# One pair of states of the scan read out by TensorE from turned states, and all decay products made by GpSimd

**Profile.** The page is one execution under the profiler, slowest core; times in us unless marked ns, Lnnn a source line. Parts: engine busy times, 40 slices in busy tenths (PEclk is TensorE's granted clock), DMA queues, the critical chain, the costliest instruction groups (busy, mean ns, idle before and its releaser), DMA issues. The chain is left out here.

```text
span 1563.4 us, 30596 instructions
## 1 busy us (share of the span) xinstructions
PE 1136.9 (73%) x6868; PEld 711.3 (45%) x6868; DVE 1311.1 (84%) x6998; ACT 674.7 (43%) x1834; POOL 894.5 (57%) x1520
## 2 busy tenths in 40 slices
PE   4679895587787768788777777777777777455553
PEld 2134332233233323335677667676777665233221
DVE  5645566999999999955888888888888886999996
ACT  3522395545455454414333333333333334454531
POOL 1000021999999999943656566665656563354555
PEclk9879997979888887998555555555555556676655
DMA  3035324205012040046000000000000000000000
GB/s 99 8 100 180 96 62 82 40 0 108 0 40 69 1 108 1 0 105 93 3 7 0 7 0 7 0 7 0 7 7 0 7 0 8 2 5 6 6 6 8
DMA packets 89289, 50.01 MB, mean 32 GB/s; under 512 B 58686, under 2 KB 74544, under 8 KB 89008
## 3 DMA queue, kind: packets, MB, share of 16 engines
q1 hardware_dynamic: 89224, 49.35, 13.9%
HBM read 44.61 MB, written 4.46 MB: 31 GB/s over the span
## 5 line engine op out<-in xcount | busy, mean ns | idle before, releaser
L2617 DVE TENSOR_TENSOR_SCAN ls_st<-ls_a,ls_carry,ls_b_ps 128x512 f32<-128x512 f32 x192 | 234.8, 1266 | 7.3 <-ACT ls_a L2531 7.3
L2438 POOL TENSOR_TENSOR ls_qs<-ls_st,l1s_qq 128x1024 f32<-128x1024 f32 x96 | 225.2, 2357 | 18.5 <-PE ls_y_ps L2477 13.9
L2477 PE MATMUL ls_y_ps<-ls_qs,top_ident 128*128 128x512 f32 x384 | 187.3, 636 | 9.2 <-POOL ls_qs L2438 9.2
L1967 ACT ACTIVATE tc_wb<-tc_state_ps 128x34 f32<-128x34 f32 x257 | 51.4, 200 | 323.7 <-PE tc_state_ps L1955 323.0
L2531 ACT ACTIVATE ls_a<-ls_a 128x1024 f32<-128x1024 f32 x96 | 101.1, 1057 | 171.8 <-POOL ls_a L2425 128.3
L2425 POOL TENSOR_TENSOR ls_a<-ls_sig,ls_nk 128x1024 f32<-128x1024 f32 x72 | 169.3, 2351 | 5.8 <-ACT ls_nk L2516 5.8
L1955 PE MATMUL tc_state_ps<-l1t_grad,l1t_up 128*64 128x17 f32 x1024 | 164.2, 268 | 0.0
L1955 PEld LDWEIGHTS tc_state_ps<-l1t_grad,l1t_up 128*64 128x64 f32 x1024 | 153.6, 227 | 0.0
L1943 PE MATMUL tc_p_ps<-tc_wb,l1t_ab 128*64 128x17 f32 x512 | 93.3, 263 | 75.5 <-DVE tc_wb L2043 72.9
L1803 POOL COPY l1t_raw<-l1t_kT 128x32 f32 (+1 forms) x65 | 13.8, 212 | 215.7 <-PE tc_state_ps L1955 215.7
L2477 PEld LDWEIGHTS ls_y_ps<-ls_qs,top_ident 128*128 128x128 f32 x384 | 81.2, 214 | 121.2 <-issue 102.4
(11 more groups left out here) (435 smaller groups left out, 3452.0 us busy)
## 6 DMA issues: line engine op xcount, KB each, us to landing
moe_share<-comb_scratch SPq DMA_DIRECT2D x64, 128.0 KB, 2.8
l1s_kk<-k_scratch SPq DMA_DIRECT2D x32, 256.0 KB, 7.4
l1s_qq<-q_scratch SPq DMA_DIRECT2D x32, 256.0 KB, 8.1
l_moe_w<-in_moe_w SPq DMA_DIRECT2D x34, 192.0 KB, 2.5
turned_scratch<-l1t_token SPq DMA_DIRECT2D x8, 256.0 KB, 3.7
l1t_rows<-turned_scratch SPq DMA_DIRECT2D x8, 256.0 KB, 5.3
emb_ids_i<-in_ids SPq DMA_DIRECT2D x1, 1024.0 KB, 4.9
l1t_raw<-in_cos SPq DMA_DIRECT2D x4, 256.0 KB, 3.6
```

Of the source, the lines that this page charges most:

```text
L2438: nc.gpsimd.tensor_tensor(qs[n % QS][:], st[n % ST][:], qq[:, 2 * p:2 * p + 2, :], ALU.mult).then_inc(S["qs_ready"], 1)
L2477: mm = nc.tensor.matmul(y_ps[:], ident[:], qs[n % QS][:, j, :], start=False, stop=(p == PAIRS_N - 1 and j == 1))
L2617: V.tensor_tensor_scan(st[n % ST][:, j, :], a_[p][:, j, :], b_ps[:, j, :], carry[:, k % NT, 2 * p + j:2 * p + j + 1], ALU.mult, ALU.add).t ...
```

**Starting point.**

| | before |
|---|---|
| median of three runs | 1566.35 us |
| the profiled execution's own time, and its span | 1565.22 us, 1563.4 us |
| granted TensorE clock, mean of the span | 0.701 |
| VectorE, ScalarE, GpSimd, TensorE busy over the span | 1311.1, 674.7, 894.5, 1136.9 us |
| starts of the first and the last of the 192 scans | 268.5 and 670.2 us |
| L2598, decay product on VectorE | 24 x 1219 ns |
| L2425, decay product on GpSimd | 72 x 2351 ns |
| L2516, copy of 128x512 out of PSUM by ScalarE | 592 ns |
| L2537, carry of two columns by ScalarE | 0.19 us each |

**Task.**

```python
def longhorn_scan(xc, dtv, k, q, dt_b, Dp):
    def step(S, inp):
        x_t, dt_t, k_t, q_t = inp
        d = jax.nn.sigmoid(dt_t + dt_b)
        k2 = k_t * k_t
        d = d / (1.0 + d * jnp.sum(k2, -1, keepdims=True))
        S = S * (1.0 - d[:, :, None] * k2[:, None, :]) + (d * x_t)[:, :, None] * k_t[:, None, :]
        y_t = jnp.einsum('bdn,bn->bd', S, q_t) + Dp * x_t
        return (S, y_t)
    ...
y = longhorn_scan(xc, dtv, k, q, dt_head_b, D_param)
y = y * jax.nn.silu(z)
h_red = y @ reduce_w.T
```

**Modification.** Pair 1 (`TURNED`) is no longer multiplied by GpSimd. TensorE transposes its two states in blocks of 128 tokens into the feed buffer in PSUM, ScalarE copies them to SBUF, and TensorE multiplies them with diagonal matrices made of the query's row, which GpSimd makes once per chunk. GpSimd makes the decay products of all four pairs; VectorE makes none. The gated y is written over the gate's own buffer.

```diff
@@ gpsimd
+                def make_diagonals(c):
+                    pool.wait_ge(qq_loaded[TURNED], 32 * (c + 1))
+                    if c:
+                        pool.wait_ge(S["turned_added"], c * NT)
+                    for j in range(2):
+                        i_ = nc.gpsimd.tensor_tensor(q_diag[:, j], qq[:, 2 * TURNED + j, :].rearrange("p (x t) -> p x t", t=D),
+                                                     ident[:].unsqueeze(1).broadcast_to([D, NCH, D]), ALU.mult)
+                    i_.then_inc(S["q_diag_ready"], 1)
...
+                make_a(0)
                 make_a(1)
                 for n in range(N):
                     k, p = n // PAIRS_N, n % PAIRS_N
-                    if p != 2 and n + 2 < N:
+                    if n + 2 < N:
                         make_a(n + 2)
...
+                    if p != TURNED:
+                        multiply(n)
+                    elif k % NT == 0:
+                        make_diagonals(k // NT)
@@ tensor
+                def turn_states(n):
+                    k = n // PAIRS_N
+                    for j in range(2):
+                        feed = turn_at[k] - 1 + j
+                        pe.wait_ge(S["st_ready"], 2 * n + j + 1)
+                        if feed > 2:
+                            pe.wait_ge(S["taken"], feed - 2)
+                        for x in range(NCH):
+                            mm = nc.tensor.transpose(feed_ps[:, feed % 2, x * D:x * D + D], st[n % ST][:, j, x * D:x * D + D], ident[:])
+                        mm.then_inc(S["fed"], 1)
+
+                def add_turned(k):
+                    pe.wait_ge(S["q_diag_ready"], k // NT + 1)
+                    for j in range(2):
+                        pe.wait_ge(S["taken"], turn_at[k] - 1 + j)
+                        for x in range(NCH):
+                            mm = nc.tensor.matmul(y_ps[:, x * D:x * D + D], st_turned[:, j, x, :], q_diag[:, j, x, :], start=False,
+                                                  stop=False, skip_group_check=True)
+                    mm.then_inc(S["turned_added"], 1)
 
                 def read_out(n):
                     k, p = n // PAIRS_N, n % PAIRS_N
...
+                    if p == TURNED:
+                        turn_states(n)
+                        return
+                    pe.wait_ge(S["qs_ready"], product(n) + 1)
...
+                    if p == TURNED + 1:
+                        add_turned(k)
@@ scalar
+                def keep_turned(k):
+                    if k:
+                        act.wait_ge(S["turned_added"], k)
+                    for j in range(2):
+                        act.wait_ge(S["fed"], turn_at[k] - 1 + j)
+                        nc.scalar.activation(flat(st_turned[:, j]), feed_ps[:, (turn_at[k] - 1 + j) % 2, :],
+                                             ACT.Copy).then_inc(S["taken"], 1)
...
+                    if p == TURNED + 1:
+                        keep_turned(k)
                     if n + 1 < N and p == PAIRS_N - 1:
                         add_one(n + 1)
@@ vector
                     if n >= ST:
-                        dve.wait_ge(S["qs_ready"], n - ST + 1)
+                        if (n - ST) % PAIRS_N == TURNED:
+                            dve.wait_ge(S["fed"], turn_at[(n - ST) // PAIRS_N])
+                        else:
+                            dve.wait_ge(S["qs_ready"], product(n - ST) + 1)
                         dve.wait_ge(S["carry_ready"], n - ST + 1)
...
-                    if k:
-                        dve.wait_ge(S["red_ready"], k)
-                    V.tensor_tensor(yg[:], y_ps[:], zg[k % 2][:], ALU.mult).then_inc(S["yg_ready"], 1)
+                    V.tensor_tensor(zg[k % 2][:], y_ps[:], zg[k % 2][:], ALU.mult).then_inc(S["yg_ready"], 1)
...
-                make_a(0)
                 make_dx(0)
                 for n in range(N):
                     k, p = n // PAIRS_N, n % PAIRS_N
                     make_b(n, 0)
                     make_b(n, 1)
                     if p == PAIRS_N - 1 and k + 1 < TILES:
-                        make_a(n + 1)
                         make_dx(k + 1)
```

More of the change, by code:

```diff
@@ L2350, in longhorn_scan @@
     ST, QS = 3, 3
-    POOL_A = PAIRS_N - 1
+    TURNED = 1
     with Scope(nc, "ls") as s:
@@ L2362, in longhorn_scan @@
         carry = s.sb("carry", [D, NT, NS])
-        yg = s.sb("yg", [D, CH])
+        q_diag, st_turned = (s.sb(x, [D, 2, NCH, D]) for x in ("q_diag", "st_turned"))
         feed_ps = s.ps("feed", [D, 2, CH])
@@ L2370, in longhorn_scan @@
         S = {n: s.sem(n) for n in (
-            "zero_carry fed taken dt_ready sig_ready gate_ready dx_ready dve_a_ready pool_a_ready "
-            "a1_ready b_ready st_ready carry_ready qs_ready y_ready yg_ready red_ready red_stored").split()}
+            "zero_carry fed taken dt_ready sig_ready gate_ready dx_ready a_ready "
+            "a1_ready b_ready st_ready carry_ready qs_ready q_diag_ready y_ready turned_added yg_ready red_ready red_stored").split()}
         flat = lambda ap: ap.rearrange("p a b -> p (a b)")
@@ L2382, in refills @@
             return out
-        row_at, z_at, feeds = {}, {}, 0
+        product = lambda n: n // PAIRS_N * (PAIRS_N - 1) + n % PAIRS_N - (n % PAIRS_N > TURNED)
+        row_at, z_at, turn_at, feeds = {}, {}, {}, 0
         for p in range(PAIRS_N):
@@ L2395, in longhorn_scan @@
                 z_at[n // PAIRS_N] = feeds
+            if n % PAIRS_N == TURNED + 1:
+                feeds += 2
+                turn_at[n // PAIRS_N] = feeds
         with nc.Block() as block:
@@ L2409, in _ @@
                         fetch_keys(sp, broadcast, c, p)
-                        sp.wait_ge(S["qs_ready"], n + 1)
+                        if p == TURNED:
+                            sp.wait_ge(S["q_diag_ready"], c)
+                        else:
+                            sp.wait_ge(S["qs_ready"], product(n) + 1)
                         fetch_queries(sp, broadcast, c, p)
@@ L2425, in make_a, with multiply @@
                     nc.gpsimd.tensor_tensor(a_[p][:], wide(sig[k % 2][:]), nk2[:, 2 * p:2 * p + 2, :],
-                                            ALU.mult).then_inc(S["pool_a_ready"], 1)
+                                            ALU.mult).then_inc(S["a_ready"], 1)
+                def make_diagonals(c):
[6 more added lines that the diff above has]
+                    i_.then_inc(S["q_diag_ready"], 1)
+                def multiply(n):
+                    k, p, m = n // PAIRS_N, n % PAIRS_N, product(n)
+                    pool.wait_ge(S["st_ready"], 2 * n + 2)
+                    if k % NT == 0:
+                        pool.wait_ge(qq_loaded[p], 32 * (k // NT + 1))
+                    if m >= QS:
+                        pool.wait_ge(S["y_ready"], m - QS + 1)
+                    nc.gpsimd.tensor_tensor(qs[m % QS][:], st[n % ST][:], qq[:, 2 * p:2 * p + 2, :],
+                                            ALU.mult).then_inc(S["qs_ready"], 1)
+                make_a(0)
                 make_a(1)
@@ L2454, in project_dt @@
                     if k:
-                        pe.wait_ge(S["dve_a_ready"], k)
                         pe.wait_ge(S["dx_ready"], k)
@@ L2464, in reduce_tile @@
                         pe.wait_ge(S["red_stored"], c)
-                    nc.tensor.matmul(red_ps[:], w_red[:, i, :], yg[:], start=(i == 0),
+                    nc.tensor.matmul(red_ps[:], w_red[:, i, :], zg[k % 2][:], start=(i == 0),
                                      stop=(i == NT - 1)).then_inc(S["red_ready"], 1)
+                def turn_states(n):
[16 more added lines that the diff above has]
+                    mm.then_inc(S["turned_added"], 1)
                 def read_out(n):
@@ L2473, in read_out @@
                             reduce_tile(k - 1)
-                        nc.tensor.matmul(y_ps[:], d_diag[:, i, :], xc[:, i, c * CH:c * CH + CH], start=True, stop=False)
-                    pe.wait_ge(S["qs_ready"], n + 1)
+                        nc.tensor.matmul(y_ps[:], d_diag[:, i, :], xc[:, i, c * CH:c * CH + CH], start=True, stop=False,
+                                         skip_group_check=True)
+                    if p == TURNED:
+                        turn_states(n)
+                        return
+                    pe.wait_ge(S["qs_ready"], product(n) + 1)
                     for j in range(2):
-                        mm = nc.tensor.matmul(y_ps[:], ident[:], qs[n % QS][:, j, :], start=False,
-                                              stop=(p == PAIRS_N - 1 and j == 1))
+                        mm = nc.tensor.matmul(y_ps[:], ident[:], qs[product(n) % QS][:, j, :], start=False,
+                                              stop=(p == PAIRS_N - 1 and j == 1), skip_group_check=True)
                     mm.then_inc(S["y_ready"], 1)
+                    if p == TURNED + 1:
+                        add_turned(k)
                 project_dt(0)
@@ L2503, in _ @@
                 act.wait_ge(loaded, LOADED)
```

(15 more changed lines are left out.)

**Predicted.** It took a closed loop of VectorE, TensorE and ScalarE as the bound: tiles of about 20.1 us instead of 16.5 to 16.8, 3.4 us for 23 tiles, 78 us, plus a few at chunk ends: 1646 us, range 1612 to 1674.

**After the run.** Slower: a run takes 3.4% more time than it did.

| | before | after |
|---|---|---|
| median, four runs of each | 1566.51 us | 1619.4 us |
| ratio to before, 95% interval | | 1.0335, 1.0323 to 1.0347 |
| the profiled execution's own time, and its span | 1565.22, 1563.4 us | 1619.4, 1617.5 us |
| gate of the first tile starts | 295.47 us | 297.44 us |
| gate of the last tile but one starts | 667.24 us | 717.57 us |

The change makes the kernel slower by 52.9 us. Nearly all of it is in the scan, between the gates: the 22 intervals from the first gate to the last but one take 420.13 us instead of 371.77 us, 48.4 us more. The first gate comes 2.0 us later, and the last interval is 1.6 us longer.

What follows compares the result with a forecast made beforehand.

Steps and rivals of the forecast that it cites:

- VectorE set the pace before, and GpSimd was nearly as full: In the scan, before the change: VectorE waits only 7.3 us ahead of 192 scans; GpSimd's seven products fill about 16.4 us a tile.
- a few microseconds of gain at most: In the scan: GpSimd, still making seven products, would hold a tile at about 16.5 us even if all else were hidden.
- The loop and its direction: In the scan, gate to transposes to ScalarE's addition to next scan: tiles of about 20.1 us; slower by over 0.2%, chance 0.91.
- The fixed part: In the loop, from pair 0's scan start to the next gate's end: VectorE has 10.1 us of work.
- The size: Over the scan: 3.4 us for 23 tiles, 78 us, with the scan starting about 10 us after the gate.
- the step that put pair 0 at 6.9 us after the gate's end: On TensorE in the loop: pair 0's last product is added 6.9 us after the gate's end, before pair 1 is turned.
- The transposes were put at 1.1 us: On TensorE, after pair 0 in the loop: eight transposes add about 1.1 us.
- From their end to the scan: On ScalarE, after the transposes: copies the second state (0.6 us), keeps a carry (0.2), adds one (1.06), before the scan.
- The chunk ends: At the three chunk ends: a few microseconds more, as ScalarE also takes rows ahead of the same addition.

**Why the prediction was right about the loop and 27 us too high.**

**The main cause, as measured.** The kernel got 52.9 us slower (1566.51 to 1619.4 us) because the turned pair closed a loop over three engines. VectorE gates a tile; TensorE, in program order, reduces it, starts the next y, adds pair 0 and only then turns pair 1; ScalarE waits for the transposes in its own order before it adds one to the decays that VectorE's next scan needs. With the transposes moved ahead of the wait for the gate, and all instructions kept, the kernel took 1562.65 us. With only ScalarE's addition moved ahead of its copies it took 1566.8 us. With the order kept, and TensorE given unused products to make until the gate, it took 1574.16 us: the loop costs this much because TensorE, idle before the gate, does a large part of its steps at half clock. The Trainium skill, "PSUM — Partial Sum Buffer", section "Engine vs sequencer instructions", says that the queues of ScalarE, VectorE and GpSimd are strictly first in, first out, and that matmuls start and complete in program order. The trace agrees: ScalarE stood 8.09 us at the copy of the turned states while the addition behind it was needed.

**VectorE set the pace before, and GpSimd was nearly as full: right.** With the loop opened a tile took 16.18 us, seven products of GpSimd at 2.31 us each, where it had been 16.48. (The prediction put the seven at about 16.5 us, from their durations of 2.36 us; but they start 2.31 us apart, the end of one overlapping the start of the next.) The forecast was that GpSimd would leave a few microseconds of gain at most; 3.9 us came (ratio 0.9978, 0.9964 to 0.9991). That GpSimd was what held it is shown by halving its query products of two pairs, which leaves their second states out of y: then VectorE ran without a gap at 15.55 us a tile within the chunks, and the kernel took 1547.41 us.

**The loop and its direction: right.** The prediction named its parts, and the waits show each of them, with 81.1 us of idle time ahead of the scans instead of 7.3. The fixed part, from pair 0's scan to the end of the next gate, was put at 10.1 us and is 10.1 us.

**The size: too high.** The prediction had the scan start 10 us after the gate, so tiles of 20.1 us, and 78 us in all. Measured within the chunks were mostly 8.15 and 9.4 us in turn (the gates 18.25 and 19.5 us apart, less 10.1); away from the three chunk ends a tile took 18.7 us on average. What failed is the step that put pair 0 at 6.9 us after the gate's end. That figure came from one tile of the trace before, in which TensorE ran at half rate almost to the end of pair 0:

```profile
516.02 2.08 PE L2465 MATMUL ls_red_ps<-ls_yg,l1s_w_red 128*128 128x512 f32 x2 [3.18 <-DVE ls_yg L2626]
...
517.89 1.91 PE L2474 MATMUL ls_y_ps<-l1s_xc,l1s_d_diag 128*128 128x512 f32 x2
```

From 516.0 to 521.0 us the granted clock was 0.50, and from there to the end of pair 0 at 522.75 us it was 0.67; at full clock the same two steps take 1.12 and 1.02 us. This tile is the latest of that trace: in its 23 tiles pair 0 was added between 3.75 and 6.8 us after the gate. After the change it was added between 5.3 and 6.8 us after the gate, behind the first tile, and 6.0 us on average. The transposes were put at 1.1 us; each group lasts 1.04 us, and begins before pair 0's last pass has ended, so that it adds 0.9. From their end to the scan it takes 1.8 us where about 2 were put. The chunk ends were to cost a few microseconds more than the others. Their tiles are longer, 21.6 to 21.7 us, but they were 18.4, 18.4 and 20.1 us before: the change cost 3.2, 3.3 and 1.6 us there, no more than the 3.4 us that the prediction gave every tile.

**What the prediction left unsaid: the clock.** It took a duration at half clock as fixed. In the changed kernel TensorE's reduction takes 2.07 us after 5.04 us of idle time, and with TensorE kept busy 1.12 us after 0.97 us. The granted clock from 480 to 540 us is 0.83 in the one kernel, a mix of the two levels 1.2 and 2.4 GHz, and 1.00, all at 2.4 GHz, in the other. With four unused products that keep TensorE busy before the gate, the same loop took 16.55 us a tile and the kernel 1574.16 us, 45 us less. The Trainium skill, "TensorE: Matmul & The Clock Gate", section "What's actually happening", says that the default state is throttled and activity releases the throttle; this run agrees, as the added activity alone took the granted clock from 0.83 to 1.00. The clock also explains a part of why ScalarE's reordering gave 52.6 us. To take the 1.8 us from the transposes' end to the scan out of 22 tiles would have given 40. But the shorter loop left TensorE 1.6 to 3.4 us idle before most gated tiles, where it had been 4.2 to 5.0, and the transposes ended 1.0 us earlier on average, 6.0 instead of 7.0 us after the gate. Another 5.5 us came at the chunk ends, where the reordering also took two copies of rows out of the addition's way; how much of this is the clock's isn't shown.

How the two causes share the loss can't be said as a sum: removing either brings back most or all of it (52.6 or 56.8 us by order, 45.2 by the clock). At full clock the loop takes 16.55 us a tile, hardly more than the 16.48 us of the kernel before and only a little more than the 16.18 us that GpSimd needs; at half clock it is far longer than both. The first gate comes 2.0 us later. Before it, VectorE waits 5.5 us ahead of the scans for ScalarE's additions, where it waited 0.2 us, but has two products less to make; no run tests this.

**What to carry to other kernels.**

Before handing a buffer's read-out to another engine, follow that engine's program order back from the new read: if it stands behind a wait for the engine that needs the buffer, it closes a loop, and where that is longer than the busiest engine's work, its length is the new pace. Place such work ahead of the wait, and on the copying engine behind what others wait for. Where such a loop runs through TensorE after an idle stretch, a part of its steps can run at half clock: take their times from several tiles and not from one, here 3.75 to 6.8 us for the same steps.

**What the runs showed of the hardware that was not expected.**

- More work made the kernel faster: four unused products of 128x512 a tile (eight passes, 3.6 us) brought 1619.4 us down to 1574.16 us and the granted clock of the scan from between 0.83 and 0.89 up to 1.00 (windows of 60 us).
- The half clock feeds back, and not evenly. With the loop as changed TensorE idled the same 5.04 us before more than half of the gated tiles, yet the transposes ended 6.3 us after the gate in one tile and 7.5 us in the next, and the tiles alternated between 18.25 and 19.5 us. With the reordered ScalarE it idled 1.6 to 3.4 us before all but the first and the last tile, and they ended after 4.6 or 6.1 to 6.3 us within the chunks. Kept busy, with 0.2 to 1.6 us of idle time before all but the first and the last, they ended after 4.63 us in all tiles but the first and those at a chunk end.
- The clock can fall after the idle stretch, when TensorE already works again. With the reordered ScalarE it idled 3.3 us up to 518.48 us. The granted clock was 1.00 in that stretch and still 1.00 from 518.4 to 519.5 us, in the reduction; from 519.5 to 523.8 us, in the D term and pair 0, it was 0.60. So the pace of the first passes after a wait doesn't tell that of the next ones.
- Transposes of 128x128 f32 are cheap: in the kernel kept busy, at a granted clock of 1.00, eight of them span 1.04 us. The four passes of 128x512 that add one pair span 1.88 us there, and the sixteen passes of 128 columns against the diagonals 1.95 us, about the same as those four.
